# First-layer attention: one head to a 32-row tile, both kinds of scores per head, one exponential over two banks, and a new order of the steps

## The chip, the cores and the metric

One Trainium2 chip, all eight NeuronCores. Each core runs the same program, and each works on all 32 batches in the first layer and on its own four in the rest. The time is device microseconds of the slowest core. The profile is one execution, seen on the slowest core. TensorE (PE) multiplies matrices, VectorE (DVE), ScalarE (ACT) and GpSimd (POOL) work elementwise, and SyncE (SP) issues DMAs; ACT and POOL issue some too. PSUM has eight banks of 512 fp32 columns, into which TensorE writes.

## What is computed

Two layers of cross-attention with a feed-forward part each, on 32 batches of 128 tokens with 128 features and 16 heads of 8 features. Cut to what matters:

```
x = x + xattn0(layernorm(x), ctx)      # q = x Wq + bq, k = ctx Wk + bk, v = ctx Wv + bv, per head:
                                       # softmax(q k^T / sqrt(8)) v, then Wo and bo
x = x + ffn0(layernorm(x))             # fake-quantised, one scale over the whole of x
x = x + xattn1(layernorm(x), ctx)      # same, no q and k bias, masked scores
x = x + moe1(layernorm(x))             # 16 experts, 4 per token, and a shared one
```

The scale in ffn0 is a maximum over all batches, which is why every core runs the first layer on all 32. The second layer runs on a core's own four batches.

## The kernel before

The first layer takes the batches in chunks of four (512 tokens). A chunk passes four **pieces**, each a projection on TensorE and a copy on ScalarE: keys (K), values (V), the normalised input turned (XT), and queries (Q). Keys and queries are kept in fp16 as a high part (`HL`, written by ScalarE, `keep_piece`) and a low part (VectorE, `make_low`).

Each batch b then goes through a pipeline, one step s of the loop to a batch:

- step b, `scores` (L561 to L583): the scores with queries on the partitions, from the high parts alone, half of the heads at a time. A row group of 32 partitions holds four heads; the key operand `KD` holds the keys of four heads masked apart, so that one matmul of 32 rows gives 512 columns, four heads of 128 keys. `KD` is made by `spread_k`, four VectorE instructions a chunk (L946). VectorE takes the **maxima** of both halves (L975), each over 1024 columns in two banks. From batch 3 on both halves use banks 0 and 1, so scores wait for the maximum before.
- step b+1: the maxima are turned by a matmul, `turn_maxima`; ScalarE copies them (`keep_maxima`, tile MT) and issues the DMA (`store_maxima`) that puts them as an extra row beside the query operand.
- step b+3, `scores_T` (L586 to L602): the **turned scores**, keys on the partitions, with the high and low parts in three terms (high times high, low times high, high times low) and the row of maxima, which takes the maximum off. One matmul does four heads: 97 rows (3 x 32 + 1) and 512 columns, the queries of the four heads being kept apart by zeros in `QDW`. The operands `KPB` and `QDW` are made by storing `HL` to HBM and loading it in the other layout. There are four such matmuls a batch, in banks 2 and 3 by turns, and ScalarE takes one **exponential** over 512 columns (`probs`, L818) after each.
- step b+4: `product_v` (weighted values, 16 matmuls in four column groups), the copy OT (`keep_out_T`), `turn_out` (transposes), the division by the sum on VectorE (`invert`, `scale_out`).
- step b+5: `turn_normed`, the copy OF, `project_out`, and `residual` on VectorE.

Every engine has its program written out by hand: in each step an engine goes through its list of these functions in order, and waits on semaphores. A table `PIECES` says in which step a piece of a chunk is made, `TL = 3` how many steps the turned scores lag. SP's queue carries, in order, the stores of keys and queries, the loads of the operands, the context chunks and some of x. The second layer has its own loop, in the same functions, with a mask added by a matmul. `warm` are matmuls without a use that keep TensorE busy.

## Time and profile before

| | |
|---|---|
| median of 3 runs | 289.74 us (288.99 to 294.91) |
| span of the profiled execution, slowest core | 288.9 us (the eight cores: 285.5 to 288.9) |
| TensorE busy | 269.6 us, 93% |
| VectorE busy | 223.2 us, 77% |
| ScalarE busy | 185.9 us, 64% |
| GpSimd busy | 160.2 us, 55% |
| first maximum of batch 0 / of batch 31 | 15.80 / 149.60 us |
| first maximum of the second layer | 216.20 us |

The profiled execution's own time outside the profiler is not among the three runs; its span stands 0.8 us under their median. Busy time is the union of an engine's records. Those of TensorE include the way through the array, so that a matmul's record is longer than its turn, and records overlap. "x2" behind a row means two instructions in one record.

### The profile page before, as it was taken

Reading aid. Unit: us, or ns where it says so; the run is one execution under the profiler, and the core shown is the slowest. Engines: PE = TensorE matmul, PEld = TensorE weight load, DVE = VectorE, ACT = ScalarE, POOL = GpSimd, SP = SyncE. Lnnn points to the kernel's source line nnn. Section 1 sums busy time; section 2 is a strip of 40 time slices with the busy share of each in tenths; the row PEclk is TensorE's granted clock in tenths of the full one; section 3 lists DMA queues with packets and bytes.
Section 4 is the critical chain, followed back from the end, with each engine's and each line's share of the span. In section 5 each row is a group of like instructions: output and inputs, shape, how many; then the busy total and the mean of one; then the engine's idle time right before and its main releaser. Section 6 shows DMA issues by size and latency. Waiting matters only on the chain. (4 is left out here: it accounts for less than half of the span.)

```text
span 288.9 us, 6991 instructions; the slowest of 8 cores (285.5 to 288.9 us)
## 1 busy us (share of the span) xinstructions
PE 269.6 (93%) x2476; PEld 161.7 (56%) x2476; DVE 223.2 (77%) x467; ACT 185.9 (64%) x397; POOL 160.2 (55%) x220
## 2 busy tenths in 40 slices
PE   8998989999999999999999988889899898999995
PEld 8765545655555564564645784238773357644442
DVE  3685978988999989898898865999759316778673
ACT  6326677877878777877878547994231673546653
POOL 9169726069688896999192514983055002107761
PEclk9999999999999999999999999999999999999999
DMA  6656585546556455574420000000003000000000
GB/s 166 193 109 149 153 214 123 176 117 179 169 147 190 132 153 160 144 215 123 119 57 5 2 2 0 1 0 3 0 2 110 1 2 2 0 1 1 2 0 36
DMA packets 26004, 24.27 MB, mean 84 GB/s; under 512 B 4145, under 2 KB 23794, under 8 KB 25970
## 3 DMA queue, kind: packets, MB, share of 16 engines
q1 hardware_dynamic: 21072, 18.91, 23.9%
q0 software_dynamic: 1008, 3.34, 4.2%
q10 hardware_dynamic: 3890, 1.57, 2.3%
q8 instruction: 20, 0.33, 0.5%
q14 instruction: 14, 0.11, 0.1%
HBM read 16.33 MB, written 7.34 MB: 82 GB/s over the span
## 5 line engine op out<-in xcount | busy, mean ns | idle before, releaser
L975 DVE TENSOR_REDUCE M<-PS 128x8 bf16<-128x1024 f32 x72 | 87.5, 1221 | 15.5 <-PE PS L582 14.6
L818 ACT ACTIVATE PT<-PS 128x512 f32<-128x512 f32 x144 | 82.7, 594 | 16.1 <-PE PS L601 13.8
L601 PE MATMUL PS<-QDW,KPB 97*128 97x512 f16 x144 | 47.6, 381 | 2.6 <-DMA QDW<-MT 2.1
L1168 PE MATMUL PS<-onesf 128*128 128x128 f32 x332 | 46.9, 291 | 1.4 <-DVE onesf L1156 1.1
L1168 PEld LDWEIGHTS PS<-onesf 128*128 128x128 f32 x332 | 43.2, 204 | 4.0 <-issue 2.8
L628 PE MATMUL PS<-PT,VR 128*25 128x128 f32 x1152 | 39.0, 275 | 0.1
L628 PEld LDWEIGHTS PS<-PT,VR 128*25 128x25 f32 x1152 | 28.7, 103 | 9.3 <-issue 8.6
L582 PE MATMUL PS<-KD,HL 32*128 32x512 f16 x144 | 27.9, 384 | 3.4 <-DVE M L975 1.8
L1624 POOL TENSOR_TENSOR HLE<-HE,HH 128x512 f16<-128x512 f32 x15 | 17.3, 1158 | 19.2 <-ACT HH L1740 19.1
L164 POOL TENSOR_TENSOR RSTD<-VAR,CONST 128x3 f32<-128x3 f32 (+2 forms) x5 | 3.9, 776 | 37.9 <-DVE VAR L159 37.0
L439 POOL TENSOR_SCALAR NWT<-STATS 128x4 f32<-128x4 f32 x14 | 2.8, 196 | 39.4 <-DVE STATS L135 39.4
L582 PEld LDWEIGHTS PS<-KD,HL 32*128 32x128 f16 x144 | 6.7, 90 | 31.5 <-DVE M L975 18.2
L837 ACT COPY OT<-PS 128x256 f32<-128x256 f32 x36 | 13.4, 373 | 14.5 <-PE PS L628 14.5
L601 PEld LDWEIGHTS PS<-QDW,KPB 97*128 97x128 f16 x144 | 15.8, 110 | 7.1 <-issue 3.1
L953 DVE RECIPROCAL REC<-PS 128x16 f32<-128x16 f32 x36 | 9.0, 249 | 12.9 <-PE PS L640 12.8
L794 ACT ACTIVATE HL<-PS,packed 128x512 f16<-128x512 f32 x17 | 11.7, 689 | 10.6 <-PE PS L549 8.6
L135 DVE BATCH_NORM_STATS2 STATS<-X 128x6 f32<-128x256 f32 x34 | 14.2, 422 | 3.8 <-DMA X<-in_x 3.8
L1537 ACT ACTIVATE SL<-PS,SWX 128x512 f32<-128x512 f32 (+1 forms) x24 | 16.7, 755 | 0.5 <-PE PS L1488 0.5
L640 PE MATMUL PS<-packed,OT 128*128 128x128 f32 x72 | 15.4, 295 | 0.2 <-ACT OT L837 0.2
L654 PEld LDWEIGHTS PS<-packed,OF 128*128 128x128 f32 x72 | 11.9, 191 | 6.4 <-issue 5.7
L1798 DVE TENSOR_TENSOR HU<-PS,SLE 128x512 f32<-128x512 f32 x17 | 11.5, 688 | 4.8 <-PE PS L1630 4.7
L440 POOL TENSOR_TENSOR NWT<-NWT,CONST 128x4 f32<-128x4 f32 x14 | 14.3, 1022 | 1.2
(223 smaller groups left out, 569.4 us busy)
## 6 DMA issues: line engine op xcount, KB each, us to landing
k_scratch<-HL SPq DMA_DIRECT2D x27, 128.0 KB, 3.0
q_scratch<-HL SPq DMA_DIRECT2D x27, 128.0 KB, 2.7
KPB<-k_scratch SPq DMA_DIRECT2D x9, 384.0 KB
QDW<-q_scratch SPq DMA_DIRECT2D x36, 96.0 KB
CX<-in_ctxT SPq DMA_DIRECT2D x9, 256.0 KB, 4.4
X<-in_x SPq DMA_DIRECT2D x6, 256.0 KB, 4.4
w_raw<-in_w POOLq DMA_DIRECT2D x6, 256.0 KB, 4.4
w_raw<-in_w POOLq DMA_DIRECT2D x3, 320.0 KB, 3.9
```

The costliest lines, as they stand in the source:

```text
L135: return nc.vector.bn_stats(STATS[:, which, b:b + 2, :].rearrange("p j s -> p (j s)"), X[:, b:b + 2, :].rearrange("p j d -> p d j"))
L440: link(nc.gpsimd.tensor_tensor(r, v, CONST[:, 1, :], ALU.pow))
L582: ins = nc.tensor.matmul(bank[at + k], HL[rows, u, q_hi, tok], KD[rows, u, :, tok], start=first, stop=True, tile_position=(rows.start, 0))
L601: nc.tensor.matmul(bank[2 + g % 2], KP[u][0:MROW + 1, g, tok], QD[u][0:MROW + 1, g, :, tok], start=first, stop=True).then_inc(st_mm, 1)
L628: ins = nc.tensor.matmul(bank[4][32 * c:32 * c + VS, half * S:(half + 1) * S], values[:, start:start + VS], PT[:, b % 2, n // HG, n % HG * ...
L640: ins = nc.tensor.transpose(bank[6][:, half * S:(half + 1) * S], OT[:, b % 2, half * S:(half + 1) * S], identf)
L818: nc.scalar.activation(PT[:, b % 2, g, :], bank[2 + g % 2], ACT.Exp, scale=SCALE).then_inc(exped, 1)
L837: nc.scalar.copy(OT[:, b % 2, :], bank[4][:, 0:2 * S]).then_inc(ot_kept, 1)
L975: nc.vector.tensor_reduce(M[:, b % 2, 2 * HG * half:2 * HG * (half + 1)], PS[:, at:at + 1024].rearrange("p (h t) -> p h t", t=S), AX.X, AL ...
L1168: nc.tensor.matmul(at, onesf[:, :], onesf[:, :], start=True, stop=True)
L1537: nc.scalar.activation(SL[0:rows, m % RING, :], bank[m % 2][0:rows, :], ACT.Silu, scale=SWX[0:rows, i:i + 1]).then_inc(silu, 1)
L1624: return engine.tensor_tensor(HL[:, j % SLOTS, :], hidden(j), HH[:, j % SLOTS, :], ALU.subtract)
```

## The change

In words:

- One head to a tile of 32 rows: the operands `QP` and `KP` replace `QDW` and `KPB`. In row group g stand the 24 rows (3 terms x 8 features) of one of its four heads, and the maximum's row as the 25th; the four heads lie one after another along the free dimension. There are three such buffers (`RING_P = 3`) instead of two, and nothing is kept apart by zeros, so the zero fills go. ScalarE fills all of `KP` with the scale of the maxima's row at the start.
- `scores_T` does two row groups at a time: eight matmuls of 25 rows and 128 columns into two banks. `probs` is one exponential over the two banks, two a batch. In the first layer both pairs use banks 2 and 3, in the second the second pair uses banks 0 and 1.
- From chunk 2 on (`MASKED = 2`) `scores` uses the same operands, eight matmuls of 24 rows and 128 columns for half of the heads, and waits at a chunk's first batch for the loads (`prob_in`). `spread_k` stays for chunks 0 and 1 and for the second layer's keys.
- New order: pieces are made in the order K, XT, V, Q and earlier; the loads go earlier; TensorE's turned pairs follow the scores of each half; ScalarE's order in a step is exponential, maxima's copy, OF, DMA issue, OT, exponential, pieces; VectorE's `residual` goes behind `scale_out`.

TensorE's program before, from the scores of a batch to those of the next. L582 are scores, L601 turned scores, L628 the weighted values, L613 the maxima turned, L650, L640 and L654 the output's transposes and projection, L558 a query piece:

```order
L582 MATMUL PS<-KD,HL 128x512 x2
L628 MATMUL PS<-PT,VR 25x128 x16
L613 MATMUL PS<-packedb,M 16x128
L650 MATMUL PS<-packed,OQ 128x128
L601 MATMUL PS<-QDW,KPB 128x512 x2
L582 MATMUL PS<-KD,HL 128x512 x2
L640 MATMUL PS<-packed,OT 128x128 x2
L558 MATMUL PS<-XNT,packed 128x512
```

The same in the changed kernel, in a step with a transposed-input piece (L541). L584 are scores, L615 turned scores, L644 the weighted values, L629 the maxima, L666, L656 and L670 the output:

```order
L584 MATMUL PS<-KP,QP 128x128 x8
L615 MATMUL PS<-QP,KP 128x128 x8
L644 MATMUL PS<-PT,VR 25x128 x16
L629 MATMUL PS<-packedb,M 16x128
L666 MATMUL PS<-packed,OQ 128x128
L584 MATMUL PS<-KP,QP 128x128 x8
L615 MATMUL PS<-QP,KP 128x128 x8
L656 MATMUL PS<-packed,OT 128x128 x2
L541 MATMUL PS<-packed,XN 128x128 x4
L670 MATMUL PS<-packed,OF 128x128
```

The turned scores now stand directly behind each half's scores, ahead of the weighted values and ahead of the output's transposes.

ScalarE's program before, one step of a batch with a value piece (L802). L837 is the copy OT, L824 the maxima's copy, L842 OF, L831 the DMA issue, L818 the exponentials:

```order
L837 COPY OT<-PS 128x256
L824 ACTIVATE MT<-PS 16x128
L842 COPY OF<-PS 128x128
L818 ACTIVATE PT<-PS 128x512
L831 DMA QDW<-MT 1x16x128
L818 ACTIVATE PT<-PS 128x512 x3
L802 COPY VR<-PS 128x64x8
```

And in the changed kernel, where L844 is OT, L834 the maxima's copy, L849 OF, L839 the DMA issue and L827 the exponentials:

```order
L827 ACTIVATE PT<-PS 128x1024
L834 ACTIVATE MT<-PS 16x128
L849 COPY OF<-PS 128x128
L839 DMA QP<-MT 4x4x128
L844 COPY OT<-PS 128x256
L827 ACTIVATE PT<-PS 128x1024
L802 ACTIVATE HL<-PS,packed 128x512
```

The copy OT has moved from the head of the step to behind an exponential, the maxima's copy and the DMA issue.

The diff, cut to its core:

```diff
-MROW = 3 * R
+MROW = 3 * DK
+RING_P = 3
+MASKED = 2
-        QDW = sb("QDW", [P, 2, NG * HG * CT // 2])
-        KPB = sb("KPB", [P, 2, NG, CT], F16)
+        QP = sb("QP", [P, RING_P, HG, CT], F16)
+        KP = sb("KP", [P, RING_P, HG, CT], F16)
...
         def k_loads(scratch, u):
-            return [(KP[u][0:MROW, :, :], scratch.rearrange("(g r) t -> r g t", g=NG))]
+            rows = scratch.rearrange("(g h r) t -> g r h t", g=NG, h=HG)
+            return [(KP[R * g:R * g + MROW, u, :, :], rows[g]) for g in range(NG)]
...
-                PIECES += [(4 * c + p - 5, c, p) for c in range(2, chunks) for p in range(4)]
+                PIECES += [(4 * c + n - 7, c, p) for c in range(3, chunks)
+                           for n, p in enumerate((K_PIECE, XT_PIECE, V_PIECE, Q_PIECE))]
...
+            def turned_bank(pair):
+                return 2 if first or pair == 0 else 0
...
+                            if first and half == 0 and b % CB == 0 and c >= MASKED:
+                                pe.wait_ge(prob_in[p_slot(c)], 16 * NPROB * (c // RING_P + 1))
...
+                            if first and c >= MASKED:
+                                for h in range(HG):
+                                    for k in range(2):
+                                        g = 2 * half + k
+                                        rows = slice(R * g, R * g + MROW)
+                                        ins = nc.tensor.matmul(bank[at + k][:, h * S:(h + 1) * S], QP[rows, p_slot(c), h, tok],
+                                                               KP[rows, p_slot(c), h, tok], start=True, stop=True,
+                                                               tile_position=(rows.start, 0))
+                                ins.then_inc(s_mm, 1)
+                                return
...
-                            nc.tensor.matmul(bank[2 + g % 2], KP[u][0:MROW + 1, g, tok], QD[u][0:MROW + 1, g, :, tok],
-                                             start=first, stop=True).then_inc(st_mm, 1)
+                            for h in range(HG):
+                                for k in range(2):
+                                    rows = slice(R * (2 * pair + k), R * (2 * pair + k) + MROW + 1)
+                                    ins = nc.tensor.matmul(bank[at + k][:, h * S:(h + 1) * S], KP[rows, u, h, tok],
+                                                           QP[rows, u, h, tok], start=first, stop=first or h == HG - 1,
+                                                           tile_position=(rows.start, 0))
+                            ins.then_inc(st_mm, 1)
...
+                            at = 512 * turned_bank(pair)
+                            nc.scalar.activation(PT[:, b % 2, 2 * pair:2 * pair + 2, :].rearrange("p g t -> p (g t)"),
+                                                 PS[:, at:at + 1024], ACT.Exp, scale=SCALE).then_inc(exped, 1)
...
-                            act.dma_start(QD[u][MROW:MROW + 1, :, :, tok].rearrange("p g h t -> p (g h) t"),
-                                          MT[:, b % 2, :]).then_inc(m_in[b % 2], 16)
+                            act.dma_start(QP[MROW:P:R, u, :, tok], MT[:, b % 2, :]).then_inc(m_in[b % 2], 16)
...
-                            if alive(o):
-                                keep_out_T(o)
+                            if alive(t_):
+                                probs(t_, 0)
                             if alive(s - 1):
                                 keep_maxima(s - 1)
                             if alive(o - 1):
                                 keep_out_F(o - 1)
...
                             if alive(s - 1):
                                 store_maxima(s - 1)
...
+                            if alive(o):
+                                keep_out_T(o)
...
+                            if alive(t_):
+                                probs(t_, 1)
...
-                                if c != 1 and s == (nb if c == chunks else 4 * c - 3 if c else -8):
+                                if c in (0, chunks) and s == (nb if c == chunks else -8):
                                     spread_k(c)
```

## Rows read from the trace of the kernel before

**Rows 1.** Windows, batches 8 to 27: us, busy by engine, clock, DMA share, GB/s
```profile
core 1: us, PE busy (x) PEld busy (x) DVE busy (x) ACT busy (x) POOL busy (x), PEclk, DMA share, GB/s
...
102.83:120.42 17.59, 16.95 (x208) 9.86 (x204) 16.07 (x30) 13.58 (x33) 14.42 (x24) 1.00 0.56 155
...
sum 87.21, PE 84.77 PEld 49.33 DVE 79.85 ACT 68.34 POOL 66.92; mean PE 16.95 PEld 9.87 DVE 15.97 ACT 13.67 POOL 13.38
```
**Rows 2.** Timeline, PE, one step: start us, us, line, what [idle before]
```profile
62.91 0.39 PE L582 MATMUL PS<-KD,HL 32*128 32x512 f16 x2
63.23 1.07 PE L628 MATMUL PS<-PT,VR 128*25 128x128 f32 x32
...
64.96 0.39 PE L582 MATMUL PS<-KD,HL 32*128 32x512 f16 x2
65.28 0.44 PE L640 MATMUL PS<-packed,OT 128*128 128x128 f32 x2
65.72 1.10 PE L549 MATMUL PS<-CX,packed 128*128 128x512 f32 x2
66.66 0.39 PE L654 MATMUL PS<-packed,OF 128*128 128x128 f32 x2
66.88 0.60 PE L601 MATMUL PS<-QDW,KPB 97*128 97x512 f16 x2
67.41 0.39 PE L582 MATMUL PS<-KD,HL 32*128 32x512 f16 x2
```
**Rows 3.** Waits from 50.56 to 137.77 us: us in total, times, longest
```profile
PEld PS L582 <- DVE M L975: 12.8, 25, 1.0
```
**Rows 4.** Groups by line and shape: count, busy us, mean ns, idle before
```profile
L818 ACT ACTIVATE PT<-PS 128x512 f32<-128x512 f32 x144 | 82.7, 594 | 16.1 <-PE PS L601 13.8 <-issue 0.3
...
L628 PEld LDWEIGHTS PS<-PT,VR 128*25 128x25 f32 x1152 | 28.7, 103 | 9.3 <-issue 8.6 <-ACT PT L818 0.6
...
L837 ACT COPY OT<-PS 128x256 f32<-128x256 f32 x36 | 13.4, 373 | 14.5 <-PE PS L628 14.5
...
L946 DVE TENSOR_SCALAR KD<-HL,packed 128x512 f16<-128x512 f16 x32 | 9.4, 358 | 0.0
...
L850 ACT ACTIVATE QDW<-onesf 128x4096 f32<-128x4096 f32 x1 | 3.6, 3599 | 0.0
```
**Rows 5.** Timeline of the first batches: PE, the ACT key copy, an SP issue
```profile
9.65 0.69 ACT L794 ACTIVATE HL<-PS,packed 128x512 f16<-128x512 f32 x1 [2.46 <-PE PS L549]
...
19.42 0.36 SPq L390 DMA_DIRECT2D QDW<-q_scratch  x1
...
27.62 0.38 PE L601 MATMUL PS<-QDW,KPB 97*128 97x512 f16 x1 [0.80 <-DMA QDW<-MT]
...
41.00 0.38 PE L601 MATMUL PS<-QDW,KPB 97*128 97x512 f16 x1 [1.33 <-DMA QDW<-MT]
```
**Rows 6.** Timeline, PE in the feed-forward part, eight 16-bit matmuls
```profile
207.23 0.62 PE L1511 MATMUL PS<-WDT,HQ 128*128 128x128 bf16 x8
```
**Rows 7.** Timeline, ACT, the step of Rows 2 (ACTq is its DMA issue)
```profile
64.64 0.26 ACT L824 ACTIVATE MT<-PS 16x128 f16<-16x128 f32 x1
...
64.93 0.51 ACTq L831 DMA_DIRECT2D QDW<-MT  x1
64.95 1.19 ACT L818 ACTIVATE PT<-PS 128x512 f32<-128x512 f32 x2
```
**Rows 8.** Timeline, PE, a value piece: eight records of 128 columns
```profile
34.77 1.06 PE L554 MATMUL PS<-packed,CX 128*128 128x128 f32 x8
```
**Rows 9.** Timeline, DVE maxima of batches 28, 31; ACT copies OT after
```profile
137.77 1.23 DVE L975 TENSOR_REDUCE M<-PS 128x8 bf16<-128x1024 f32 x1 [0.34 <-PE PS L582]
...
149.60 1.23 DVE L975 TENSOR_REDUCE M<-PS 128x8 bf16<-128x1024 f32 x1
...
153.84 0.37 ACT L837 COPY OT<-PS 128x256 f32<-128x256 f32 x1 [0.38 <-PE PS L628]
...
163.10 0.37 ACT L837 COPY OT<-PS 128x256 f32<-128x256 f32 x1 [0.76 <-PE PS L628]
```
**Rows 10.** DMA issues: what, queue, count, KB each, us to landing
```profile
q_scratch<-HL SPq DMA_DIRECT2D x27, 128.0 KB, 2.7
```

More of the change, by code:

```diff
@@ L272, in piece_bank @@
                     return bank[6]
+                if first and (c, p) == (1, K_PIECE):
+                    return bank[7]
                 return bank[(0, 1, 6, 5)[p]] if first and c == 0 else bank[5]
@@ L276, in q_slot, with p_slot @@
                 return c % 2
+            def p_slot(c):
+                return c % RING_P if first else P_SLOT1
+            def turned_bank(pair):
+                return 2 if first or pair == 0 else 0
             def v_slot(c):
@@ L319, in layer @@
                 root = sem(f"own_root_{t}") if first else None
-                NPROB = (1 if first else 0) + HG
+                NPROB = (NG if first else 0) + NG
                 def wait(eng, semaphore, value):
@@ L492, in _ @@
                             for s in range(START, LAST + 3):
-                                if s == -3:
-                                    pool.wait_ge(xn0, 2)
-                                    nc.gpsimd.memset(KP[1][MROW:MROW + 1, :, :], MSCALE).then_inc(rows_set[1], 1)
-                                    pool.wait_ge(rows_set[1], 1)
-                                    nc.gpsimd.memset(QDW[:, 1, :], 0.0).then_inc(zeroed[1], 1)
-                                for c in range(2, chunks):
-                                    if s == 4 * c - 2:
-                                        spread_done(pool, c)
-                                for c in range(chunks):
-                                    if c > 0 and s == (4 * c - 8 if c < 3 else 4 * c - 6):
+                                for c in range(1, chunks):
+                                    if s == (c - 5 if c < 3 else 4 * c - 10):
                                         normalise_in(c)
@@ L536, in piece @@
                             out = piece_bank(c, p)
-                            if not first or n > 4:
-                                wait(pe, kept, n - 1 if first and n == 5 else n)
+                            if not first or n > 5:
+                                wait(pe, kept, n - 1 if first and n == 6 else n)
                                 wait(pe, low, sum(order[cp] < n for cp in LOWS))
@@ L566, in scores @@
                             if at < 4:
-                                wait(pe, maxed, 2 * b + half - (1 if b < TL else 0))
+                                wait(pe, maxed, 2 * b + half - (1 if b < TL or (b, half) == (TL, 0) else 0))
                             else:
@@ L621, in product_v @@
                             for half in range(2):
[L622 removed]
+                                pe.wait_ge(exped, 2 * b + half + 1)
                                 for j in range(2):
@@ L660, in turn_biases @@
                             pe.wait_ge(rest_in, 16 * len(rest_loads))
+                            pe.wait_ge(low, low_order[1, K_PIECE] + 1)
                             for l in range(2):
```

194 lines of the change are left out of this document (79 added, 115 removed).

## The prediction

> **What bounds the kernel now.** The stretch that the change touches is the first layer's attention over 32 batches. I read the windows first: five windows from the first maximum of batch 8 to that of batch 28, four batches each [rows 1]. The slowest lasts 17.59 us, all together 87.21 us, so 4.36 us a batch, with the clock granted at 1.00. In the mean window VectorE is busy for 15.97 us and TensorE for 16.95: neither has much left, and the reader is to see that both are near the wall time. The timeline of one batch step then shows how they hold each other [rows 2]: TensorE issues the scores of half the heads at 62.91, of the other half at 64.96 and the next batch's at 67.41; between them lie the weighted values (63.23), a projection piece (65.72) and the output projection (66.66). That is 4.50 us in which TensorE goes through its list in order. The waits of the same stretch say what TensorE waits for most [rows 3]: its score loads wait 12.8 us in 25 places for a maximum, while VectorE in turn has no more than its 1.5 us a window to spare. So time comes off only if the whole ring VectorE, TensorE, ScalarE gets shorter, not if one engine gets less to do.
>
> **What the change removes, and what covers it.** VectorE: the masked keys of chunks 2 to 7 are no longer made, 6 x 4 instructions of 0.358 us, which overlap to some 1.35 us a chunk [rows 4], 8 us in all. VectorE's mean window falls to 14.6 us of work; alone that shortens nothing unless TensorE and ScalarE also come round sooner. ScalarE: four exponentials of 0.594 us become two over 1024 columns. The 4096-column fill took 3.599 [rows 4], so a column costs (3.599 - 0.594) / 3584 = 0.84 ns and the long one 0.594 + 0.43 = 1.02 us; a batch saves 2.38 - 2.04 = 0.34 us of ScalarE, which is not the bound. At the start, one fill of 3.6 us becomes three of 2048 columns, 1.9 each; they start as the old one did and end some 2.0 us later, near 9.2, while the first key copy runs at 9.65 [rows 5]: hidden with about 0.5 us to spare, and what is over that would move the whole start. GpSimd loses two fills and a wait, all off the path. SyncE issues three more key loads a chunk of some 0.4 us (the issue at 19.42 [rows 5]), on a queue with nothing else due then.
>
> **TensorE's new matmuls.** A turned score was one matmul of 97 rows and 512 columns, about 0.22 us; a pair of them is now eight of 25 rows and 128 columns, in two row groups. I take a round of two at 0.057 us. Two rows bear on it. Matmuls of 128 columns in 16 bits, each with its own weights, stand (0.62 - 0.22) / 7 = 0.057 us apart [rows 6]. And the 32 records of the weighted values, in four column groups, run as eight rounds in (1.07 - 0.29) / 7 = 0.11 us each, with their weight loads of 0.103 us [rows 4] beside them [rows 2]. So eight matmuls take 0.23 us, as the pair of score matmuls does now. The bounds: 0.057 if the row groups run side by side, 0.114 if they run one after another. The first is nearer, as the old score pair of two row groups is one record of 0.39 us, no longer than one matmul [rows 2].
> The Trainium skill has a rule against this ("TensorE: Matmul & The Clock Gate", the list of what overlaps in its Part 3): a weight load runs beside matmuls in flight only when its row group is another. By it each round would wait for its own load. The rows of the weighted values speak otherwise, as their loads go on beside matmuls of the same column group; it is a rival below.
>
> **The new ring.** I follow one step of a batch from 8 on, from TensorE's first score (0), in the new order. Scores of the first half take 0.23; the first turned pair follows in the same mode, its last round starts at 0.40 and has its 0.22 us, so the exponential starts near 0.67 and ends at 1.69. ScalarE's next are the maxima's copy (0.26), the output copy OF, the DMA issue of the maxima, and only then the copy OT that the transposes of the output wait for. The old trace prices this [rows 7]: the DMA issue begins at 64.93, 0.03 after the maxima's copy ends (64.64 + 0.26), takes 0.51, and the instruction behind it, the second of the two exponentials, starts at 64.95 + 1.19 - 0.60 = 65.54, that is 0.10 after the issue ends at 65.44. So the maxima's copy ends at 2.00, the issue at 2.54, and OT runs from 2.64 to 3.01 (0.373 each [rows 4]). TensorE is at the transposes earlier: old first to second scores 2.05, less the two old turned scores 0.44 (0.22 each, as 0.60 - 0.38), plus the new pair 0.23, is 1.84; scores and turned pair add 0.46 and the mode change 0.09 (67.41 - 66.88 - 0.44): 2.39 [rows 2]. So it **waits about 0.68 us for OT in each step**, the place of the exponentials' and VectorE's waits of now. From 3.07 (a handover of 0.06, estimated) come the transposes 0.27, the key or query piece 0.94 (66.66 - 65.72), the projection 0.22 and the mode change 0.09: 4.59 us. With the value piece (8 x 0.11 = 0.88 [rows 8]) it is 4.53, with the transposed-input piece (4 x 0.11 = 0.44) 4.09, without a piece 3.65. VectorE has time in each of these: its two maxima, and the work between, end before.
> By the new table, batches 8 to 27 hold ten key or query pieces, five value pieces, four transposed inputs and one step without: 45.9 + 22.65 + 16.36 + 3.65 = 88.56 against 87.21, **+1.35**. Batches 28 to 30 take 11.83 now [rows 9] and 10.95 then, **-0.9**.
>
> **Start and end.** Two stalls of now are TensorE waiting for operands at the end of a step, 0.80 us at 27.62 and 1.33 at 41.00 [rows 5]. The turned scores move behind the next batch's scores, so a transfer has that much longer. Against that, pieces of chunk 2 and the biases' matmuls move into steps 1 and 2. Bounds: nothing to 2.1 us won; I take **-0.9**, as the first wait sits on a load that is issued as late as before. The tail (batch 32 on) goes 9.26 us in three steps between copies OT [rows 9]. Then each pair of exponentials has only one pair of banks, so turned scores and exponentials take turns: 2 x (0.23 + 0.22 + 0.06 + 1.02 + 0.06) = 3.2 us a step, and 3.9 where the last maxima still go out, 10.3: +1.0, less what fits in the gaps: **+0.8**, bounds 0 and 1.5. In the second layer the mask matmuls stay four a batch, and each pair of halves has its own banks: 0, bounds -1.5 and +1.5.
> Sum: 1.35 - 0.9 - 0.9 + 0.8 = +0.35 us. The profiled execution spans 288.9 us, 0.8 under the median of 289.74; I add to the median and predict **290.0 us**.
>
> **Rivals.**
> *OT is not held* (faster, 0.22): if the issue of the new DMA, to four partitions instead of one, is short, or does not hold the copy behind it, the 0.68 us go and the ring closes at what TensorE and VectorE need, 3.9 us with a key or query piece and about 3.8 where VectorE's 14.6 us a window bind: about 15.5 a window. Over five windows that is 9.7 us: 280. For it speaks VectorE's relief; against it, every issue of the old kernel has 0.51 us, and its follower waits.
> *Row groups one after another* (slower, 0.13): the switch is the round's time, and it decides from about 0.08 us on. At 0.114 the eight rounds ahead of the exponential add 0.46 us to each of 24 steps, 11 us, and half of it in five early steps and the tail 2.4: 303. A second form of it has the round wait for its own load, 0.057 + 0.103 [rows 4] = 0.160: 0.82 a step, 20 + 4 us, 314; it has 3 of the 13 in 100. The skill's rule named above would give this form.
> *Late operands* (slower or same, 0.10): from chunk 2 on the scores too need what went through HBM. Query copied at 0.6 of step 4c-3, low part made near 2.7, its store lands 2.7 us after issue [rows 10], near 1.2 of step 4c-2; the load must land by step 4c, 4.09 + 4.53 - 1.2 = 7.4 us later. The first load of now took 27.62 - 19.42 = 8.2 us with the start's crowd on the queues [rows 5]. At that pace each of six chunks waits 0.8: 295.
> The ring as above has 0.55.
>
> **Range and chances.** The ring's own bounds are 287 to 293. Taking in the faster rival and late operands gives **279 to 299**; left out is the serial case. A measurement of this kernel tells about 2% (5.8 us) from no change. Faster by more: 0.22 and a little of the first case, 0.23. Slower by more: 0.13, half of the late operands and a little, 0.20. Within: 0.57.
>
> **What would show it.** In the trace after: the copy OT starting 0.1 us after the end of the DMA issue, and TensorE's transposes waiting for it some 0.7 us in every step; a long exponential of 1.02 us; eight turned scores from first to last start in 0.17 us; windows of four batches near 17.7 us with VectorE busy below 15. Wrong would be: the transposes waiting for nothing (then faster), rounds of 0.1 us or more, or scores of batch 8, 12, 16 waiting for a DMA.

## The result: slower by 6%, and what the profile after shows

The changed kernel takes 308.01 us in the median of four executions (304.65 to 309.28), the kernel before 289.39; the ratio is 1.061, with an interval of 1.053 to 1.069. The forecast was 290.0, within 279 to 299. (The medians here and below are of all executions; the ratios leave out those counted as slow, which in most runs below are half of them or more and often had late loads on single cores, so that a ratio there speaks for the better half.)

The eight cores, which lay between 285.5 and 288.9 us, now differ among themselves and have a lower mean clock (span and mean granted clock of a core):

```profile
core 5: 298.4 us, clock 0.971
core 6: 295.9 us, clock 0.988
core 7: 305.4 us, clock 0.961
```

The page's slices say when the clock is missing. A slice is 7.6 us; the clock is low in the fourth, and from the seventh to the ninth:

```profile
PEclk9995995579999999999999999999999999999999
```

I cut each core's span at the first maximum of batches 0, 4, 8, 28 and 31, at the copy OT of batch 31, and at the first maximum and the last copy OT of the second layer:

| us | to batch 0 | 0 to 4 | 4 to 8 | 8 to 28 | 28 to 31 | 31 to its OT | to layer 2 | layer 2 | rest | span |
|---|---|---|---|---|---|---|---|---|---|---|
| before, core 1 (slowest) | 15.8 | 16.6 | 18.2 | 87.2 | 11.8 | 13.5 | 53.1 | 23.8 | 48.9 | 288.9 |
| before, core 6 | 16.0 | 15.6 | 16.8 | 87.2 | 11.8 | 13.5 | 53.1 | 23.8 | 48.9 | 286.8 |
| changed, core 7 (slowest) | 17.0 | 21.1 | 26.5 | 88.6 | 11.4 | 15.8 | 52.9 | 23.2 | 48.9 | 305.4 |
| changed, core 6 | 16.1 | 20.4 | 18.8 | 88.6 | 11.4 | 15.6 | 52.9 | 23.2 | 48.9 | 295.9 |

Between the slowest cores 12.8 of the 16.5 us lie in batches 0 to 8. The long stretch, 8 to 28, is 1.4 us longer.

**The steady steps.** Windows of batches 12 to 15, and the sum over 8 to 27 (columns as in [rows 1]):

```profile
82.31:100.10 17.79, 15.33 (x302) 11.63 (x296) 15.16 (x26) 13.98 (x25) 14.78 (x24) 1.00 0.50 141
...
sum 88.62, PE 76.27 PEld 57.71 DVE 76.73 ACT 69.04 POOL 62.77; mean PE 15.25 PEld 11.54 DVE 15.35 ACT 13.81 POOL 12.55
```

One step with a query piece on TensorE, from scores to scores, then the same step on ScalarE:

```profile
99.59 0.40 PE L584 MATMUL PS<-KP,QP 24*128 24x128 f16 x8
99.83 0.39 PE L615 MATMUL PS<-QP,KP 25*128 25x128 f16 x8
...
101.44 0.40 PE L584 MATMUL PS<-KP,QP 24*128 24x128 f16 x8
101.68 0.39 PE L615 MATMUL PS<-QP,KP 25*128 25x128 f16 x8
102.69 0.44 PE L656 MATMUL PS<-packed,OT 128*128 128x128 f32 x2 [0.62 <-ACT OT L844]
102.96 1.02 PE L554 MATMUL PS<-XNT,packed 128*128 128x512 f32 x2
103.83 0.38 PE L670 MATMUL PS<-packed,OF 128*128 128x128 f32 x2
104.14 0.40 PE L584 MATMUL PS<-KP,QP 24*128 24x128 f16 x8
```

```profile
100.25 1.02 ACT L827 ACTIVATE PT<-PS 128x1024 f32<-128x1024 f32 x1 [0.16 <-PE PS L615]
101.32 0.27 ACT L834 ACTIVATE MT<-PS 16x128 f16<-16x128 f32 x1
101.55 0.27 ACT L849 COPY OF<-PS 128x128 f32<-128x128 f32 x1
101.62 0.55 ACTq L839 DMA_DIRECT2D QP<-MT  x1
102.26 0.37 ACT L844 COPY OT<-PS 128x256 f32<-128x256 f32 x1 [0.45 <-issue]
```

Counted from 99.59, the exponential starts at 0.66, the issue ends at 2.58, OT starts at 2.67, the transposes at 3.10, and the step is 4.55 us. TensorE waits 0.62 us for OT, which stands behind an instruction that only issues a DMA.

**The first steps.** TensorE in step 1, a transposed input and then the key piece of chunk 2, both in one PSUM bank, and the windows around it:

```profile
21.96 0.63 PE L541 MATMUL PS<-packed,XN 128*128 128x128 f32 x4 [0.39 <-POOL XN L452]
23.26 2.07 PE L545 MATMUL PS<-CX,packed 128*128 128x512 f32 x2 [0.68 <-ACT XNT L789]
25.27 0.61 PE L591 MATMUL PS<-KD,HL 32*128 32x512 f16 x2
```

```profile
18.00:22.00 4.00, 2.89 (x17) 1.66 (x17) 4.00 (x6) 1.33 (x5) 3.30 (x9) 1.00 0.67 179
22.00:30.00 8.00, 7.32 (x26) 4.37 (x27) 3.68 (x5) 1.63 (x4) 5.47 (x11) 0.58 0.70 187
```

TensorE waits for GpSimd and for a copy of ScalarE; then the key piece takes 2.07 us, where before it took 1.02: the granted clock is 0.50 (1.2 instead of 2.4 GHz). On this core the clock stays there from 23.2 to 30.0 us. In step 2 the pair comes again: the query piece waits 0.71 us for ScalarE's copy of the value piece ahead of it.

**The wait that came.** SyncE's queue, TensorE and the windows around it:

```profile
33.45 3.44 SPq L372 DMA_DIRECT2D q_scratch<-HL  x3
36.99 1.96 SPq L389 DMA_DIRECT2D KP<-k_scratch  x4
38.99 0.71 SPq L358 DMA_DIRECT2D CX<-in_ctxT  x1
```

```profile
44.83 0.44 PE L656 MATMUL PS<-packed,OT 128*128 128x128 f32 x2 [0.58 <-ACT OT L844]
47.86 2.05 PE L545 MATMUL PS<-CX,packed 128*128 128x512 f32 x2 [2.60 <-DMA CX<-in_ctxT]
```

```profile
46.00:48.00 2.00, 0.14 (x1) 0.17 (x2) 0.00 (x0) 0.00 (x0) 0.00 (x0) 0.78 0.95 218
48.00:64.00 16.00, 15.72 (x136) 10.52 (x138) 7.67 (x13) 7.50 (x13) 7.13 (x13) 0.50 0.42 115
```

The context of chunk 3 is issued behind a query store, whose last part waits for VectorE, and behind four key loads; the key piece now stands two steps earlier and is ready before it. It waits 2.60 us, all compute engines stand still, and the next 16 us run at the lower clock. The transfer was also slow: it landed 8.7 us after its issue, where the nine context chunks take 4.4 us in the median. Six of the eight cores wait here, by 0.37 to 2.60 us; the clock fell on the two with 2.06 and 2.60.

**The tail.** Two exponentials in a row on ScalarE, the second of one batch and the first of the next, with one pair of banks for both:

```profile
166.96 1.03 ACT L827 ACTIVATE PT<-PS 128x1024 f32<-128x1024 f32 x1
168.48 1.03 ACT L827 ACTIVATE PT<-PS 128x1024 f32<-128x1024 f32 x1 [0.49 <-PE PS L615]
```

The second waits 0.49 us for scores that could only start when the first had ended.

### The profile page after: what moved, and what is told of

Same layout as the page of the kernel before. It is cut to its first block and busy times, and to the rows that moved or that the text cites. A ratio compares the mean times of both kernels' runs of the same rounds, so it can differ in the third digit from the quotient of the medians.

```text
span 305.4 us, 8248 instructions; the slowest of 8 cores (294.9 to 305.4 us)
## 1 busy us (share of the span) xinstructions
PE 265.1 (87%) x3180; PEld 178.0 (58%) x3180; DVE 221.3 (72%) x443; ACT 188.0 (62%) x327; POOL 152.8 (50%) x217
## 3 DMA queue, kind: packets, MB, share of 16 engines
q1 hardware_dynamic: 21360, 18.92, 23.2%
## 5 line engine op out<-in xcount | busy, mean ns | idle before, releaser
L827 ACT ACTIVATE PT<-PS 128x1024 f32<-128x1024 f32 x72 | 73.9, 1028 | 13.6 <-PE PS L615 12.5
L1163 PE MATMUL PS<-onesf 128*128 128x128 f32 x316 | 45.7, 296 | 1.4 <-DVE onesf L1151 1.1
L1163 PEld LDWEIGHTS PS<-onesf 128*128 128x128 f32 x316 | 41.8, 208 | 4.2 <-issue 2.9
L644 PE MATMUL PS<-PT,VR 128*25 128x128 f32 x1152 | 40.5, 283 | 0.0
L644 PEld LDWEIGHTS PS<-PT,VR 128*25 128x25 f32 x1152 | 29.7, 106 | 4.5 <-issue 0.4
L656 PE MATMUL PS<-packed,OT 128*128 128x128 f32 x72 | 16.1, 307 | 18.0 <-ACT OT L844 17.7
L615 PE MATMUL PS<-QP,KP 25*128 25x128 f16 x576 | 29.0, 220 | 0.8 <-ACT PT L827 0.8
L1617 POOL TENSOR_TENSOR HLE<-HE,HH 128x512 f16<-128x512 f32 x15 | 17.3, 1158 | 19.6 <-ACT HH L1733 19.4
L615 PEld LDWEIGHTS PS<-QP,KP 25*128 25x128 f16 x576 | 19.6, 95 | 7.2 <-issue 4.5
L844 ACT COPY OT<-PS 128x256 f32<-128x256 f32 x36 | 13.5, 374 | 14.9 <-issue 12.1
L656 PEld LDWEIGHTS PS<-packed,OT 128*128 128x128 f32 x72 | 7.5, 144 | 24.0 <-ACT OT L844 23.9
L979 DVE TENSOR_TENSOR X<-PS,X 128x128 f32<-128x128 f32 x36 | 10.4, 289 | 15.1 <-PE PS L670 15.1
L802 ACT ACTIVATE HL<-PS,packed 128x512 f16<-128x512 f32 x17 | 11.7, 689 | 14.7 <-PE PS L545 10.4
L584 PE MATMUL PS<-KP,QP 24*128 24x128 f16 x384 | 19.1, 218 | 0.0
L949 DVE RECIPROCAL REC<-PS 128x16 f32<-128x16 f32 x36 | 9.2, 256 | 12.6 <-PE PS L656 11.5
L670 PEld LDWEIGHTS PS<-packed,OF 128*128 128x128 f32 x72 | 12.5, 203 | 7.2 <-issue 5.8
L834 ACT ACTIVATE MT<-PS 16x128 f16<-16x128 f32 x36 | 9.6, 267 | 11.1 <-PE PS L629 10.1
```

Of the source, the lines that this page charges most:

```text
L584: ins = nc.tensor.matmul(bank[at + k][:, h * S:(h + 1) * S], QP[rows, p_slot(c), h, tok], KP[rows, p_slot(c), h, tok], start=True, stop=Tr ...
L615: ins = nc.tensor.matmul(bank[at + k][:, h * S:(h + 1) * S], KP[rows, u, h, tok], QP[rows, u, h, tok], start=first, stop=first or h == HG - 1,
L644: ins = nc.tensor.matmul(bank[4][32 * c:32 * c + VS, half * S:(half + 1) * S], values[:, start:start + VS], PT[:, b % 2, n // HG, n % HG * ...
L656: ins = nc.tensor.transpose(bank[6][:, half * S:(half + 1) * S], OT[:, b % 2, half * S:(half + 1) * S], identf)
L827: nc.scalar.activation(PT[:, b % 2, 2 * pair:2 * pair + 2, :].rearrange("p g t -> p (g t)"), PS[:, at:at + 1024], ACT.Exp, scale=SCALE).th ...
L844: nc.scalar.copy(OT[:, b % 2, :], bank[4][:, 0:2 * S]).then_inc(ot_kept, 1)
```

## Experiments

The stretches of all runs, as ranges over the eight cores of the profiled execution, and the totals (d3, c1 and c2 are one execution each, b5 is two; an empty field means that no ratio is on record):

| run | 0 to 4 | 4 to 8 | 8 to 28 | 31 to OT | median | ratio to before |
|---|---|---|---|---|---|---|
| before | 15.6–16.6 | 16.8–18.2 | 87.2–87.3 | 13.5 | 289.4 | 1 |
| changed | 20.3–23.6 | 17.4–26.5 | 88.6–89.6 | 15.6–18.7 | 308.0 | 1.053–1.069 |
| a1 context early | 19.6–22.2 | 17.4–18.2 | 89.2–93.3 | 15.6–18.7 | 300.3 | 1.026–1.038 |
| b1 context first | 19.5–22.1 | 17.4–17.8 | 88.6–88.7 | 15.6–16.1 | 301.9 | 1.027–1.043 |
| a2 idle matmuls | 19.3 | 19.0–26.9 | 88.6–97.6 | 15.6–16.3 | 310.2 | |
| a4 banks apart | 19.6–22.1 | 17.4–22.0 | 88.6–97.2 | 14.6 | 308.9 | 1.040–1.064 |
| d1 three edits | 18.0 | 17.4–18.6 | 88.6–91.3 | 14.6 | 296.5 | 1.018–1.027 |
| a3 copy first | 18.2–22.1 | 16.0–25.2 | 79.1–90.9 | 14.5–14.6 | 305.6 | 1.028–1.050 |
| b2 context, copy | 18.2–22.2 | 15.4–21.1 | 78.9–83.1 | 14.5–19.8 | 294.3 | 0.991–1.004 |
| b3 four edits | 18.0 | 16.2–17.5 | 78.5–81.0 | 13.7 | 286.7 | 0.965–0.986 |
| b6 six edits | 17.3 | 15.4–18.2 | 80.2–89.5 | 13.7 | 290.5 | 0.980–0.996 |
| b7 key piece back | 18.0 | 15.7–16.2 | 79.3–84.9 | 13.7–14.9 | 292.4 | |
| d2 weights later | 18.0 | 15.4–15.5 | 79.7–87.3 | 13.7 | 290.9 | 0.984–0.992 |
| f1 loads apart | 17.3 | 15.4–15.9 | 80.7–86.2 | 13.7–16.6 | 291.0 | 0.982–0.996 |
| f2 query first | 17.3 | 15.4–15.5 | 81.3–89.9 | 13.7–21.2 | 289.1 | 0.984–0.992 |
| b5 group by group | 19.6–22.1 | 17.5–17.8 | 88.8–88.9 | 15.6–18.7 | 313.0 | |
| d3 one group | 19.7–23.7 | 18.5–18.6 | 97.4–103.1 | 20.9–24.6 | 324.0 | |
| c1 masked keys | 17.3 | 16.2–16.8 | 89.3–98.1 | 13.7 | 298.5 | |
| c2 two exponentials | 17.4 | 15.4–16.0 | 79.7–85.6 | 14.2–16.1 | 286.6 | |

### The late context (a1, b1)

```diff
-  if first and c >= 2 and s == (-4 if c == 2 else 4 * c - 9):
+  if first and c >= 2 and s == (-4 if c == 2 else 4 * c - 11):   # a1
+  if first and c >= 2 and s == (-4 if c == 2 else 4 * c - 12):   # b1
```

> The changed kernel with one edit: SyncE issues the context chunk of chunk 3 and later two steps earlier (step 4c-11 instead of 4c-9), ahead of the query store of chunk 1 and the key loads of chunk 2. Theory (queue order): the key piece of chunk 3 waits 0.4 to 2.6 us for this transfer only because it is issued behind a store that waits for VectorE; then the wait goes, batches 4 to 8 take 17.4 us on all cores instead of 17.4 to 26.5, no core's TensorE clock is at 0.50 after 35 us, and the slowest core is the one with the slowest start: 299 to 301 us. Rival (the DMA engines are full there): the transfer lands as late, or the operands of batch 3 come later, some core still takes over 19 us for batches 4 to 8, and the time stays at 304 to 309.

> The changed kernel with one edit: SyncE issues the context of chunk c at step 4c-12, ahead of the query store of chunk c-2, so that it stands neither behind a wait for VectorE nor between that store and the query load behind it (issued at step 4c-11, right behind that store, it took the key piece's wait away, but the scores of a chunk's first batch then waited 0.7 to 1.5 us for the query load, and batches 8 to 28 took 89.2 to 93.3 us). Theory (order on SyncE's queue): no core waits for either, batches 4 to 8 take 17.4 us and batches 8 to 28 take 88.6 on all cores, the clock is at 0.50 only between 20 and 35 us, total 296 to 299 us. Rival (the DMA engines can't carry it in time, wherever it stands): some core waits over 0.5 us for one of them and the total stays at 300 or more.

In both the wait for the context and the low clock behind it are gone, and batches 4 to 8 take 17.4 us on most cores. In a1 the scores of later chunks wait for the query load instead (core 5, batches 11 to 31; total, times, longest):

```profile
PE PS L584 <- DMA QP<-q_scratch: 1.8, 2, 1.0
```

In b1, with the context ahead of the query store, that wait is gone too and batches 8 to 28 take 88.6 to 88.7 us on every core. Order on the queue made this loss. The profiled execution took 298.5 us as expected, but the median was 301.9: the other three took 301.8 to 302.1, and what they lost is not shown.

### The clock in the first steps (a2)

```diff
-  if 0 <= s < TL and s != 1:
-      warm(WARM_FILL, bank[4][:, 3 * P:4 * P])
+  if 0 <= s < TL:
+      warm(5 if s == 1 else WARM_FILL, bank[4][:, 3 * P:4 * P])
...
+  if s == 1:
+      warm(3, bank[4][:, 3 * P:4 * P])
-  for c, p in at_step.get(s, []):
+  for n, (c, p) in enumerate(at_step.get(s, [])):
+      if n and s in (1, 2):
+          warm(5, bank[4][:, 3 * P:4 * P])
       piece(c, p)
```

> The changed kernel with 18 more idle matmuls on TensorE in steps 1 and 2: five behind the first scores of batch 1, three ahead of the transposed input of chunk 1, five between it and the key piece of chunk 2, five between the value piece of chunk 2 and the query piece of chunk 1. Theory (clock): TensorE's waits of 0.72, 0.39 and 0.68 us there are followed by a granted clock of 0.50 for some 7 us; filled, the clock stays at 1.00 from 15 to 35 us and batches 0 to 4 take 18 to 19.5 us instead of 20.3 to 23.6. Rival (chain alone): the clock is kept but batches 0 to 4 still take over 20 us, as the pieces wait for the copies of one another. In both the later wait for the context of chunk 3 remains: 300 to 306 us.

The windows on core 5 of that run:

```profile
18.00:22.00 4.00, 4.00 (x29) 3.10 (x28) 2.86 (x4) 0.74 (x3) 3.53 (x6) 1.00 0.67 178
22.00:30.00 8.00, 8.00 (x56) 6.02 (x55) 3.35 (x4) 2.57 (x5) 5.96 (x13) 1.00 0.68 187
```

With the waits filled the clock stays, and batches 0 to 4 take 19.3 us on every core instead of 20.3 to 23.6. Both theories hold in part: 1.0 to 4.3 us were the clock behind the waits, and 3.7 (19.3 against 15.6) remain. Without the twelve idle matmuls at the end of step 2 it is 18.0 (d1), so 1.3 of the 3.7 were these, which the kernel before has as well. The Trainium skill ("TensorE: Matmul & The Clock Gate", What's actually happening) says that the gate sets the clock by how busy the engine has been; this pair of windows agrees, while the 16 us at 0.50 further up, in which TensorE shows 15.72 us of work, don't follow from the busy time of the records alone. The total did not fall, as the late context was left in: all eight cores now wait for it, by up to 3.2 us.

### The tail (a4)

```diff
+  def apart(b):
+      return first and b >= nb - TL
...
-      return 2 if first or pair == 0 else 0
+      return 2 if pair == 0 or (first and not apart(b)) else 0
```

> The changed kernel with one edit: in the last three batches of the first layer the second pair of turned scores uses banks 0 and 1, which no scores use any more. Theory (one pair of banks makes turned scores and exponentials take turns): the gaps of 0.49 us ahead of each second exponential go, and the stretch from the first maximum of batch 31 to the copy OT of batch 31 falls from 15.6 to 13 to 14 us (13.5 before the change); the total falls by some 2 us. Rival (ScalarE's order sets the tail): the stretch stays at 15 us or more.

15.6 became 14.6 us on all cores, not 13 to 14: half of the loss was the bank, the other half ScalarE's order, since the copy-first edit without this one gives 14.5 and both together 13.7. Core 1 fell to the lower clock behind a late context, so the total tells nothing.

### Are these three all of it? (d1)

The edits of b1, a2 and a4 together, without the twelve idle matmuls at the end of step 2.

> The changed kernel with its order on ScalarE as it is, and three edits: the context at step 4c-12, the idle matmuls in steps 1 and 2 (without the twelve at the end of step 2), the banks apart in the tail. Theory (the loss against the forecast lies in these three places and in nothing else): batches 0 to 4 take 18.0 us, 4 to 8 17.4, 8 to 28 88.6, 28 to 31 11.4, the tail 14.6, on all cores at a clock of 1.00, and the total is 290 to 293 us, no different from the kernel before the change. Rival (something else in the change costs time, or the loads come late again): 295 or more.

Batches 0 to 4 and the tail came as expected on every core, batches 4 to 8 on four and 8 to 28 on one, and the total is 296.5 us, 2.2% above before, as the rival said. The three take 11.5 of the 18.6 us away. What stays in the table: 2.4 us in batches 0 to 4 (18.0 against 15.6), 1.4 in the ring, 1.1 in the tail, some 0.6 in batches 4 to 8, less 0.4 and 0.8 later. On top comes the slowest of eight cores. On three of them the maxima's row is late by 0.7 to 1.0 us. On seven, batch 16 takes 4.9 to 6.8 us instead of 4.54; on the core with 6.8 TensorE stops for 0.89 us within the weighted values, for nothing that the profile names, and the cause stays open.

### The issue that holds the copy (a3, b2, b3)

```diff
-  if alive(s - 1):
-      store_maxima(s - 1)
   if alive(o):
       keep_out_T(o)
+  if alive(s - 1):
+      store_maxima(s - 1)
```

> The changed kernel with one edit: ScalarE makes the copy OT ahead of the DMA issue of the maxima, not behind it. Theory (the issue holds the copy): the transposes' wait of 0.61 us a step falls to some 0.1 to 0.2, a step with a key piece goes from 4.54 to about 4.1 us, and batches 8 to 28 take 81 to 83 us instead of 88.6; the total falls by 6 to 8 us. Rival (another engine binds at once): VectorE, busy for 35 of 40 us, holds the scores instead and batches 8 to 28 stay over 86 us. A third: the later issue makes the turned scores wait for the maxima; then their wait for the DMA shows in each step.

A step on core 1 of a3 in which nothing was late, on ScalarE and TensorE:

```profile
92.84 0.54 ACTq L839 DMA_DIRECT2D QP<-MT  x1
92.91 0.38 ACT L844 COPY OT<-PS 128x256 f32<-128x256 f32 x1
```

```profile
93.35 0.44 PE L656 MATMUL PS<-packed,OT 128*128 128x128 f32 x2
```

The copy now runs while the issue does, the transposes wait for nothing that the view marks, and batches 8 to 28 take 79.4 us on this core: 9.2 less for two calls exchanged. On other cores the context came late and the clock with it, up to 90.9.

> The edit on the context's issue, and ScalarE's copy OT ahead of the DMA issue of the maxima. On cores without a wait for the context the copy alone gave 79.1 and 79.4 us for batches 8 to 28, against 88.6. Theory (the issue holds the copy in every step, and the late context spoils what comes free): all cores take 79 to 81 us for batches 8 to 28 and 16 for batches 4 to 8, total 285 to 288 us. Rival (shorter steps make the loads late again): some cores wait for the context or the query load, batches 8 to 28 spread from 79 to 90 us, total 292 or more.

> Both edits, the idle matmuls of steps 1 and 2 (without the twelve that stood at the end of step 2), and the pairs in banks apart in the last three batches. Theory (four separate causes that add up): the first batches take 17.5 to 18.5 us at a clock of 1.00, batches 4 to 8 16, batches 8 to 28 79 to 80, the tail from batch 31 to its copy OT 13.5 to 14: total 279 to 284 us, 2 to 3.5% faster than the kernel before the change. Rival (the loads): a wait for a load lowers some core's clock again, 288 or more.

b2 shows the ring at 78.9 to 81.3 on seven cores, but on every core scores wait for a query load or turned scores for the maxima's row, up to 2.6 us at once, and the median is 294.3: its rival holds. b3, with all four edits, takes 286.7 us, between its theory and its rival. That is 7% less than the changed kernel. Against the kernel before the medians differ by 1.3% (286.7 against 290.4 in the same rounds) and the ratio is 0.975 (0.965 to 0.986), from two of its four executions: **faster by some 1 to 3%, which is not clear of the 2% that can be told from no change**. Its cores in the profiled execution, the fastest of the four at 282.5 us:

```profile
core 0: 280.7 us, clock 1.000
...
core 2: 276.9 us, clock 1.000
```

### What is left: late operands (b6, b7, d2, f1, f2)

```diff
-  PIECES += [..., (1, 1, XT_PIECE), (1, 2, K_PIECE), ...]    # b6, f1, f2: key piece of chunk 2
+  PIECES += [..., (3, 2, XT_PIECE), (3, 2, K_PIECE), ...]    #   in step 3
-  enumerate((K_PIECE, XT_PIECE, V_PIECE, Q_PIECE))
+  enumerate((K_PIECE, XT_PIECE, Q_PIECE, V_PIECE))           # b6, b7
+  ... (XT_PIECE, Q_PIECE, K_PIECE, V_PIECE)                  # f2, from chunk 4 on
-  if s == 8 * n + 2 * part + 3:                              # expert weights
+  if s == 8 * n + 2 * part + 7:                              # d2
```

> The four edits (copy OT ahead of the issue, idle matmuls in steps 1 and 2, banks apart in the tail, context earlier), and two more: the key piece of chunk 2 moves from step 1 to step 3, and from chunk 3 on the query piece is made one step earlier, ahead of the value piece, with its store and load a step earlier and the context of chunk c at step 4c-11 behind the query load of chunk c-2. Theory (what is left of the loss is the chain of pieces in steps 1 and 2, and query loads that land 1.0 to 1.25 us late): batches 0 to 4 go from 18.0 to 16 to 17 us, no scores wait for a query load, batches 8 to 28 take 78.5 on all cores, total 278 to 283 us, 2.5 to 4% faster than before the change. Rival (the moved key piece costs in step 3 what it frees in step 1, and the loads are only pushed into each other): 18 us and 284 to 290 as with four edits.

> The same without the move of the key piece of chunk 2: it stays in step 1. Theory (chain of pieces): batches 0 to 4 take 18.0 us, 1 to 2 us more than with the move, all else alike. Rival: no difference in batches 0 to 4.

The moved key piece gives 0.7 us in batches 0 to 4 (17.3 against 18.0), not 1 to 2. The query piece a step earlier took no wait away: up to 4.0 us on one core.

> The four edits (those three and the copy OT ahead of the issue) with GpSimd's loads and splits of the expert weights four steps later, so that in steps 3 to 6 they do not share the DMA engines with the operands. Theory (the late operands that are left, 0.7 to 2.1 us for the maxima's row at 41 us and 1.0 to 1.25 us for the query loads later, come from the load on the DMA engines): the wait at 41 us goes, batches 4 to 8 take 15.4 us instead of 16.2 to 17.5, the total falls by 1 to 2 us from 282 to 290. Rival (the order on the queues alone sets them): no change at 41 us.

A turned pair's wait for the maxima's row on core 1 of b3, then b3 and d2 on core 1, the window from 36 to 42 us:

```profile
42.21 0.40 PE L623 MATMUL PS<-QP,KP 25*128 25x128 f16 x8 [2.12 <-DMA QP<-MT]
```

```profile
36.00:42.00 6.00, 4.00 (x62) 2.42 (x58) 5.38 (x10) 3.90 (x7) 0.00 (x0) 1.00 0.94 235
```

```profile
36.00:42.00 6.00, 5.92 (x86) 3.61 (x90) 5.39 (x11) 5.30 (x9) 0.00 (x0) 1.00 0.86 209
```

With the weights away, TensorE is busy for 5.92 of 6 us instead of 4.00. All eight cores of b3 have that wait, 0.68 to 2.12 us, and none of d2, where batches 4 to 8 take 15.4 on all cores. So there the load on the DMA engines was it: transfers that GpSimd issues delayed one that ScalarE issues. The Trainium skill ("DMA: Bandwidth & Descriptors", Issuing engines are not separate DMA queues) says that all of them run on the same DMA engines and interleave; this pair of windows agrees. The total did not fall by the 1 to 2 us that were expected: it is 290.9. Scores on all eight cores now wait for query loads in batches 8 to 28, up to 3.1 us; in b3 four cores did, up to 1.2.

> The four edits, the key piece of chunk 2 in step 3, and all large loads that are not operands (x, the context, the feed-forward and the expert weights) in the two steps of each four in which no query store or query load is under way. Theory (the query loads that are left waiting, 0.7 to 3.1 us on some cores, share the DMA engines with such loads): no wait of TensorE for a query load or the maxima's row over 0.5 us, batches 0 to 4 17.3, 4 to 8 15.4, 8 to 28 78.5 to 79 on all cores, total 278 to 282 us. Rival (the operands' own traffic of 896 KB a chunk is enough to make them late): waits of 1 us and more stay on some cores, total 284 or more.

> The kernel with the loads kept apart, and from chunk 4 on the pieces in the order transposed input, query, key, value, so that the query piece is made in step 4c-6 instead of 4c-4 and its store and load two steps earlier, the key's one to two steps later; the context moves to step 4c-10, behind both loads. Theory (the query operands need more time, whatever else is on the DMA engines): the waits of 1.4 to 3.4 us of batches 16 to 28 for query loads go, those of batches 8 and 12 stay, batches 8 to 28 take 78.5 to 81 on all cores, total 280 to 285 us. Rival (no order makes room, the operands' traffic is too much in itself): waits of over 1 us at batches 16 to 28 stay, now for the key loads too, total 286 or more.

Both rivals hold. (The operands' own traffic is more than f1 assumed: the issues on record for a chunk are six stores of 128 KB and eight loads of 96 KB, 1.5 MB.) In f1 core 4 waits for query loads; in f2 core 1 waits for key loads, which now come last:

```profile
PE PS L587 <- DMA QP<-q_scratch: 4.5, 2, 2.8
```

```profile
PE PS L588 <- DMA KP<-k_scratch: 2.5, 1, 2.5
```

No order of the loads that was tried left none late. Which part of their way (stores, loads, the other cores' traffic) sets it stays open. None of these runs is shown to be faster than b3: their medians, 289.1 to 292.4 us, are those of the kernel before.

### Row groups, the scores and the exponential (b5, d3, c1, c2)

```diff
-  for h in range(HG):
-      for k in range(2):
+  for k in range(2):            # b5
+      for h in range(HG):
-  rows = slice(R * (2 * pair + k), R * (2 * pair + k) + MROW + 1)
+  rows = slice(R * 2 * pair, R * 2 * pair + MROW + 1)          # d3, scores alike
```

> The context's edit, and the eight matmuls of a half and of a turned pair in the other order: the four of one row group, then the four of the other, so that no two neighbours are in different row groups but one. Theory (two row groups run side by side): eight matmuls take 0.46 us from first to last instead of 0.17, the scores and the turned pair both stand ahead of the exponential, and batches 8 to 28 take some 98 us instead of 88.6. Rival (the turn of one matmul, 0.057 us, is taken whatever its row group, and the pairs are only hidden by the records' length): no change, 88.6. A third (a matmul in the same row group waits for its own weight load, 0.16 us each): over 120 us.

> The context's edit, and all eight matmuls of a half and of a turned pair in one row group: both pairs of heads read the rows of the first group, so half of the heads get the other half's scores and this part of the result is left out. Theory (two row groups run side by side): from first to last start eight matmuls take 0.39 us instead of 0.17, and a step, with scores and turned pair ahead of the exponential, 0.3 to 0.45 us longer: batches 8 to 28 take 94 to 98 us instead of 88.6. Rival (a matmul's turn is 0.028 us whatever its row group): 88.6, no change. A third (in one row group each waits for its own weight load, 0.16 us): over 110 us.

The order made next to no difference (88.8 to 88.9 against 88.6 to 88.7 in b1), so b5's theory missed: it took two groups side by side, which d3 confirms, and expected 98 us. In b5 the eight starts still stand in pairs, 12 to 17 ns apart and a pair every 0.055 us on core 3, where d3 has no pairs. So the second group's matmuls did not wait for the four of the first that stand ahead of them in the program; which group a record belongs to, the profile does not say. The single group did make a difference. Its scores and turned pair, on core 3, are 0.61 us instead of 0.40 and 0.39:

```profile
96.52 0.61 PE L584 MATMUL PS<-KP,QP 24*128 24x128 f16 x8
96.98 0.61 PE L615 MATMUL PS<-QP,KP 25*128 25x128 f16 x8
```

Less a matmul's own 0.22, eight take 0.39 us in one group and 0.17 to 0.18 in two: one every 0.056 us in a group, and two groups side by side. Batches 8 to 28 take 97.4 us at least, as the first theory said. The Trainium skill ("TensorE: Matmul & The Clock Gate", The mechanism) lists weight loads as overlapping matmuls in flight only in another row group. Here the two disagree and the measurement decides: in one group a matmul every 0.056 us is less than its weight load of 0.093 us, so that loads lie beside matmuls of the same group.

```diff
+SPREAD = 8
-  if first and c >= MASKED:
+  if first and c >= SPREAD:     # c1: all chunks by masked keys
-  if c in (0, chunks) and s == (nb if c == chunks else -8):
+  if c != 1 and s == (nb if c == chunks else 4 * c - 4 if c else -8):
```

> The six edits, with the first kind of scores undone: all chunks take their scores from the masked keys again (24 more VectorE instructions, 1.35 us a chunk), the turned scores stay one head to a tile. Theory (with the copy OT out of the way VectorE binds the step, so that the relief counts): batches 8 to 28 take 78.5 + 5 x 1.35 = 85 us. Rival (VectorE still has room, TensorE's list binds): 79 us, and the new kind of scores gave nothing.

89.3 us at least. The kernel with the six edits has no core without a late load there; b7, which differs in the first steps alone, has 79.3 on a core without one, so c1 is 10.0 above, where 6.75 were expected. Nearly all of it lies in the one step of four that makes masked keys (4.9 to 8.8 us instead of 4.0 to 4.4). There the value piece waits 0.6 to 3.7 us for VectorE's low part of the query piece, which stands behind the masked keys: 8.2 us in five places. The other steps are as long as in b7, so VectorE does not bind each step. The longest wait is one in which the four masked-key instructions take 3.56 us instead of 1.1 to 2.1, while GpSimd splits expert weights; the cause of that is not tested. In this order of pieces the new scores are worth more than their own instructions; whether the masked keys would cost less at another place in VectorE's list is not tested either.

```diff
-  nc.scalar.activation(PT[...], PS[:, at:at + 1024], ACT.Exp, scale=SCALE).then_inc(exped, 1)
+  for k in range(2):
+      ins = nc.scalar.activation(PT[...], PS[:, at + 512 * k:at + 512 * (k + 1)], ACT.Exp, scale=SCALE)
+  ins.then_inc(exped, 1)
```

> The six edits, with each exponential over two banks cut into two over one bank. Theory (the first exponential lies on the path to the copy OT, 1.19 instead of 1.03 us): 0.1 to 0.2 us a step, batches 8 to 28 take 80.5 to 82.5 instead of 78.5. Rival (VectorE binds and ScalarE has room): no change.

79.7 us on core 5, which has no late load, against 79.3 for b7 as above: 0.4 us over twenty steps, nearer to the rival's nothing than to the theory's 0.1 to 0.2 a step. The tail is 0.5 longer (14.2 against 13.7), the second layer 0.2 (23.4 against 23.2), batches 0 to 4 0.1. Together the one exponential over two banks is worth about a microsecond, a third of it in the ring.

## Why the forecast was wrong

- **The ring was right.** Its sum said +1.35 us for batches 8 to 27; all but one core show +1.3 to 1.4. OT at 2.64 (2.67), a wait of 0.68 (0.62), steps of 4.59 and 4.09 (4.55 and 4.12) came out of [rows 2, 4, 7]. The steps were off by 0.03 to 0.2 us both ways (value piece 4.53, measured 4.58; none 3.65, measured 3.84), so that the sum came to a hundredth is luck. VectorE's window was mis-sized, 14.6 against 15.35.
- **A round of 0.057 us** was right, as two and one groups show; the rival of serial groups fell.
- **OT held by the issue** was right as a loss; I saw it as the price of the new order and not as two calls to exchange. The rival *OT is not held* did not come, but its price was near: 15.5 us a window were estimated, and 15.7 came once the calls were exchanged.
- **"Start and end: -0.9" failed.** I bounded it by the two stalls of [rows 5] and let it only gain. What came is +12.8 us on the slowest core between batches 0 and 8. I named the pieces that move into steps 1 and 2 and gave them no price. Three things were not counted. Two pieces in one step share a PSUM bank, and the second waits for the first one's copy, 0.68 and 0.71 us on the slowest core; with the clock kept up and the twelve idle matmuls gone, batches 0 to 4 still take 2.4 us more than before, of which the place of the key piece is 0.7 (b6) and the rest, with the added pieces and the other idle matmuls in it, was not taken apart. The clock, 1.00 throughout before, fell in the first steps behind such waits, and once more behind the waits of 2.06 and 2.60 us. And the queue: I wrote that SyncE's queue had nothing else due, and followed the key loads, not the context behind them, whose user I had moved two steps earlier.
- **"Late operands"** was the right kind of rival with the wrong load and price: the context, not the queries, and not 0.8 us a chunk but 2.6 once, with 16 us at half clock behind it. In the faster kernels it came for the queries as well.
- **Batches 28 to 30 at -0.9** came as -0.4: a step without a piece is 3.8, not 3.65.
- **The tail at +0.8, 0 to 1.5,** came as +2.1, from ScalarE's order as well as the banks. **Layer 1 at 0** came as -0.8.

## What to carry to other kernels

Where steps are moved, write down for each queue what stands ahead of every transfer whose user is moved, and not only of the transfers that the change adds. In a kernel like this one, an instruction that only issues a DMA belongs behind the copy that another engine waits for. On eight cores the time is that of the unluckiest: a load that is late by two microseconds on one core of eight, with the lower clock behind it, is the kernel's time.

## What was not expected of the hardware

A wait of TensorE of 2.6 us was followed by 16 us at half clock, in which TensorE was busy for 15.72 of 16 us: the key, transposed-input and value pieces of three steps did not bring the clock back at once. The price of the wait was 9.1 us (26.5 against 17.4), three and a half times its length. Waits of 0.37 to 1.6 us at the same place on four other cores left the clock at 1.00.
